# An opening of one block: side input first, the first condition pieces inside the preparation, and one ScalarE table set for logarithm and exponential

## The edit

The loads of the constants are issued inside the preparing block, the side input, `ones`, `wu` and `condT` first, on a semaphore of their own; the others follow, then the weights of layer 0, then the zero fill. The preparation waits for the early four alone. The other constants and the weights are waited for in a block behind the pieces, the zero fill in one behind layer 0. The first pieces run in the preparing block, behind the preparation, in both places where `alone` did it. `preload_act_table_set` loads one ScalarE table set that holds both functions, ahead of the pieces and at the head of both attentions that have pieces beside them. In a piece, ScalarE's exponential of the logarithm moves from step 2 to 3, and its four scalings of states from steps 1 to 4 to steps 2, 4, 5 and 6.

```diff
+EXP_AND_LN = "natural_log_exp_and_others"
...
-def load_constants(nc, m, d):
-    with Stage(nc, "start") as st:
-        loaded = st.sem("loaded")
-        pairs = [(m.xT, "xT"), (m.ident, "ident"), (m.ones, "ones"), (m.wu, "wu"), (m.condT, "condT"),
-             (m.ident_b, "ident_b"), (m.mask_causal, "mask_causal"), (m.mask_window, "mask_window"), (m.mask_turned, "mask_turned"),
-             (m.later, "later"), (m.slot, "slot"), (m.within, "within"), (m.first, "first"), (m.rank, "rank8")]
-        with nc.Block() as block:
+class Arrivals(Stage):
+
+
+
+    def __init__(self, nc, m, d, side):
+        super().__init__(nc, "arrivals")
+        self.m, self.d = m, d
+        self.first = [(side, "fsideT"), (m.ones, "ones"), (m.wu, "wu"), (m.condT, "condT")]
+        self.rest = [(m.xT, "xT"), (m.ident, "ident"), (m.ident_b, "ident_b"), (m.mask_causal, "mask_causal"),
+                     (m.mask_window, "mask_window"), (m.mask_turned, "mask_turned"), (m.later, "later"), (m.slot, "slot"),
+                     (m.within, "within"), (m.first, "first"), (m.rank, "rank8")]
+        self.zeros = self.sb("zeros", [P, 1024])
...
+    def issue(self, sp, weights):
+        for tile, name in self.first:
+            sp.dma_start(tile[:], self.d[name]).then_inc(self.early, 16)
+        for tile, name in self.rest:
+            sp.dma_start(tile[:], self.d[name]).then_inc(self.late, 16)
+        for (tile, source), loaded in zip(weights.pairs, weights.loaded):
+            sp.dma_start(tile, source).then_inc(loaded, 16)
+        sp.wait_ge(self.zeroed, 1)
+        n = self.m.routed_1.clear(sp, self.zeros, self.d["null_1"], self.filled)
+        n += self.m.routed_2.clear(sp, self.zeros, self.d["null_2"], self.filled)
+        self.n_filled = 16 * n
+
+    def arrive(self, weights):
+        with self.nc.Block() as block:
             @block.sync
             def _(sp):
-                for tile, name in pairs:
-                    sp.dma_start(tile[:], d[name]).then_inc(loaded, 16)
-                sp.wait_ge(loaded, 16 * len(pairs))
+                sp.wait_ge(self.late, self.n_late)
+                for loaded in weights.loaded:
+                    sp.wait_ge(loaded, 16)
+
+    def clear(self):
+        with self.nc.Block() as block:
+            @block.sync
+            def _(sp):
+                sp.wait_ge(self.filled, self.n_filled)
...
-    def prepare(self, clear, first):
+    def prepare(self, first, pieces, arrivals=None, weights=None):
+
 
         nc, m, d = self.nc, self.m, self.d
         kT, ek, ekv, dec, rest, eps = self.kT, self.ek, self.ekv, self.dec, self.rest, self.eps
+        self.done = self.counted = first
+        self.host(pieces)
         with Stage(nc, self.name + "_first") as st:
             dw, dw2 = st.sb("dw", [P, 2 * CONDS, CT]), st.sb("dw2", [P, 2 * CONDS, CT])
             tf, dfac = st.sb("tf", [P, B]), st.sb("dfac", [P, B])
-            zeros = st.sb("zeros", [P, 1024]) if clear else None
             total = st.ps("total", [P, B])
-            loaded, own_dve, capped, ek_ready, dw_ready, w_ready, tf_sum, tf_ready, zeroed, filled = (st.sem(n) for n in (
-                "loaded", "own_dve", "capped", "ek", "dw", "w", "tf_sum", "tf", "zeroed", "filled"))
+            loaded, own_dve, capped, ek_ready, dw_ready, w_ready, tf_sum, tf_ready = (st.sem(n) for n in (
+                "loaded", "own_dve", "capped", "ek", "dw", "w", "tf_sum", "tf"))
             with nc.Block() as block:
+                def arrived(eng):
+                    if arrivals is not None:
+                        eng.wait_ge(arrivals.early, arrivals.n_early)
+                    else:
+                        eng.wait_ge(loaded, 16)
+
                 @block.sync
                 def _(sp):
-                    sp.dma_start(kT[:], d["fsideT"]).then_inc(loaded, 16)
-                    if clear:
-                        sp.wait_ge(zeroed, 1)
-                        n = m.routed_1.clear(sp, zeros, d["null_1"], filled) + m.routed_2.clear(sp, zeros, d["null_2"], filled)
-                        sp.wait_ge(filled, 16 * n)
+                    if arrivals is not None:
+                        arrivals.issue(sp, weights)
+                    else:
+                        sp.dma_start(kT[:], d["fsideT"]).then_inc(loaded, 16)
+
+                @block.gpsimd
+                def _(pool):
+                    if arrivals is not None:
+                        arrivals.zero(pool)
 
                 @block.tensor
                 def _(pe):
+                    arrived(pe)
                     pe.matmul(total[:, :], m.ones[0:64, :], m.condT[:, :], start=True, stop=True).then_inc(tf_sum, 1)
-
-                @block.gpsimd
-                def _(pool):
-                    if clear:
-                        pool.memset(zeros[:, :], 0.0).then_inc(zeroed, 1)
 
                 @block.scalar
                 def _(act):
+                    arrived(act)
                     act.activation(dw[:, :, :], m.wu[:, 0, :, :], ACT.Exp).then_inc(dw_ready, 1)
                     act.wait_ge(dw_ready, 1)
                     act.activation(dw2[:, :, :], dw[:, :, :], ACT.Exp, scale=-1.0).then_inc(w_ready, 1)
@@ -169,16 +210,19 @@
                     act.activation(tf[:, :], total[:, :], ACT.Sigmoid).then_inc(tf_ready, 1)
                     act.wait_ge(capped, 1)
                     act.activation(ek[:, :, :], ek[:, :, :], ACT.Exp).then_inc(ek_ready, 1)
+                    act.preload_act_table_set(EXP_AND_LN)
+                    for step in range(self.steps()):
+                        self.scalar(act, step)
 
                 @block.vector
                 def _(dve):
                     own = Tally(dve, own_dve)
                     dve.memset(eps[:, 0:1], -LEAST)
                     dve.memset(eps[:, 1:2], LEAST)
-                    dve.wait_ge(loaded, 16)
+                    arrived(dve)
                     dve.tensor_scalar(ek[:, :, :], kT[:, :, :], 30.0, None, ALU.min).then_inc(capped, 1)
                     dve.wait_ge(tf_ready, 1)
-                    dve.tensor_scalar(self.minus[:, :], tf[:, :], -0.2, -0.8, ALU.mult, ALU.add)
+                    own.link(dve.tensor_scalar(self.minus[:, :], tf[:, :], -0.2, -0.8, ALU.mult, ALU.add))
                     own.link(dve.tensor_scalar(dfac[:, :], tf[:, :], 0.5, 0.5, ALU.mult, ALU.add))
                     dve.wait_ge(w_ready, 1)
                     for b in range(B):
@@ -189,7 +233,8 @@
                                                       op0=ALU.add, op1=ALU.mult))
                     dve.wait_ge(ek_ready, 1)
                     own.link(dve.tensor_tensor(ekv[:, :, :], ek[:, :, :], kT[:, :, :], ALU.mult))
-        self.done = self.counted = first
+                    for step in range(self.steps()):
+                        self.vector(dve, step)
...
-        if k < 3 and n:
+        if k in (0, 1, 3) and n:
             q = p - 1
             if k == 0:
                 act.wait_ge(self.s_den, q - base + 1)
@@ -280,9 +325,10 @@
             else:
                 act.wait_ge(self.s_log, q - base + 1)
                 act.activation(self.seed[:, :], self.seed[:, :], ACT.Exp, scale=-1.0).then_inc(self.s_seed, 1)
-        if 1 <= k < 5 and inside:
-            which, half = (k - 1) // 2, (k - 1) % 2
-            act.wait_ge(self.s_ahead, 4 * (p - base) + k)
+        if k in (2, 4, 5, 6) and inside:
+            at = (2, 4, 5, 6).index(k)
+            which, half = at // 2, at % 2
+            act.wait_ge(self.s_ahead, 4 * (p - base) + at + 1)
...
-    def alone(self):
-
-        with self.nc.Block() as block:
-            @block.vector
-            def _(dve):
-                for step in range(self.steps()):
-                    self.vector(dve, step)
-
-            @block.scalar
-            def _(act):
-                for step in range(self.steps()):
-                    self.scalar(act, step)
...
             @block.scalar
             def _(act):
+                if beside is not None:
+                    act.preload_act_table_set(EXP_AND_LN)
                 if not plain:
                     act.wait_ge(s_scales, 1)
...
             @block.scalar
             def _(act):
+                act.preload_act_table_set(EXP_AND_LN)
+
                 def keep_v(jobs):
                     for job in jobs:
...
-        load_constants(nc, m, d)
         with Gains(nc, m, d, "gains") as gains:
-            with weights_l0(nc, d) as w:
-                gains.prepare(True, 0)
-                gains.host(2).alone()
-                w.arrive()
+            with weights_l0(nc, d) as w, Arrivals(nc, m, d, gains.kT) as arrivals:
+                gains.prepare(0, 2, arrivals, w)
+                arrivals.arrive(w)
                 layer0(nc, m, d, w, gains)
+                arrivals.clear()
             with WideWeights(nc, d, "l1a") as w:
                 with weights_l0f(nc, d) as w_ffn:
                     w.start(*w.pairs)
...
             with Gains(nc, m, d, "gains4") as gains:
```

(21 more changed lines are left out.)

## The program it belongs to

```
def cond(r, k, v, w, u, time_emb):          # k = v = the side input, r = x
    tf = sigmoid(sum(time_emb, -1))
    decay = exp(-exp(w)) * (0.5 + 0.5 * tf)
    ek = exp(minimum(k, 30)); ekv = ek * v
    nf, df = forward scans  a = a * decay + ekv_t,  b = b * decay + ek_t
    nb, db = the same scans backward
    euk = exp(minimum(u + k, 30))
    num = nf + nb - ekv + euk * v
    den = df + db - ek + euk
    return sigmoid(r) * (num / maximum(den, 1e-8)) * (0.8 + 0.2 * tf)
```

## Baseline

| | |
|---|---|
| time, median of 3 (lowest to highest) | 1712.79 us (1710.78 to 1727.09) |
| the profiled execution: time, span | 1704.38 us, 1703.1 us |
| TensorE busy in the span | 1061.4 us, 62% |
| VectorE busy | 981.6 us, 58% |
| ScalarE busy | 619.4 us, 36% |
| GpSimd busy | 350.0 us, 21% |
| mean share of the DMA engines and VectorE busy, 12.3 to 56.5 us | 99%, 4.83 us |
| mean share of the DMA engines and VectorE busy, 56.5 to 99.8 us | 0%, 33.97 us |
| granted TensorE clock, mean | 0.835 of full speed |

### Profiler output for the unedited kernel

One profiled execution on the slowest core, in us unless ns is written; L12 is line 12 of the kernel. 1 busy time (PEld: TensorE's weight loads), 2 busy tenths in 40 slices (PEclk: granted clock), 3 DMA queues, 4 the chain that ended last, 5 costly groups with the idle time before them and its releaser, 6 DMA issues. The chain is left out here.

```text
span 1703.1 us, 17508 instructions
## 1 busy us (share of the span) xinstructions
PE 1061.4 (62%) x5548; PEld 675.4 (40%) x5548; DVE 981.6 (58%) x1992; ACT 619.4 (36%) x1376; POOL 350.0 (21%) x288
## 2 busy tenths in 40 slices
PE   0027665388888888887486730515166785788865
PEld 0013433333455454554245530203055574555433
DVE  1654777425888898787373247574944432244256
ACT  1322557101566555657323414101022220144343
POOL 0000000002222222220006700340067771000022
PEclk9996889579999999999688975757579987799787
DMA  8300000300000100000237740006067775100000
GB/s 338 127 0 2 2 3 1 124 0 7 25 13 13 38 1 13 1 1 1 70 136 258 277 182 0 1 0 229 12 178 226 233 224 179 50 2 3 1 1 25
DMA packets 46493, 127.50 MB, mean 75 GB/s; under 512 B 8387, under 2 KB 14235, under 8 KB 44195
## 3 DMA queue, kind: packets, MB, share of 16 engines
q1 hardware_dynamic: 35651, 94.91, 16.2%
q0 software_dynamic: 10752, 31.47, 5.6%
HBM read 94.77 MB, written 31.85 MB: 74 GB/s over the span
## 5 line engine op out<-in xcount | busy, mean ns | idle before, releaser
L1253 POOL DMA_INDIRECT l_moe_got<-routed_rows,l_moe_get x96 | 99.4, 1036 | 248.3 <-DVE l_moe_get L1514 219.5
L1079 POOL TENSOR_TENSOR l_attn_k<-tok 128x512 f32<-128x512 f32 x32 | 51.6, 1613 | 368.5 <-DVE tok L1106 368.5
L1319 PE MATMUL l_moe_banks<-l_moe_xsT,l_moe_wt 128*88 128x128 f32 (+1 forms) x768 | 111.1, 293 | 0.0
L1528 DVE CAST l_moe_put<-l_moe_got 64x1 uint32<-64x1 f32 (+1 forms) x128 | 19.3, 151 | 155.9 <-ACT l_moe_half L1422 98.6
L1262 POOL DMA_INDIRECT routed_out<-l_moe_y,l_moe_put x96 | 95.8, 998 | 41.2 <-issue 23.2
L1319 PEld LDWEIGHTS l_moe_banks<-l_moe_xsT,l_moe_wt 128*88 128x88 f32 (+1 forms) x768 | 100.8, 184 | 0.5 <-issue 0.4
L1415 ACT ACTIVATE l_moe_xsT<-l_moe_banks 128x256 f32<-128x256 f32 x96 | 36.7, 383 | 176.5 <-PE l_moe_banks L1308 175.8
L1046 ACT ACTIVATE l_attn_probs<-l_attn_banks,l_attn_bias 128x128 f32<-128x128 f32 (+1 forms) x128 | 52.6, 417 | 116.7 <-DVE l_attn_bias L1117 116.6
L248 DVE TENSOR_TENSOR_SCAN gains_f<-gains_dec,gains_f 128x256 f32<-128x256 f32 x128 | 89.2, 756 | 0.3
L1106 DVE TENSOR_TENSOR tok<-l_attn_banks,l_attn_sin 64x512 f32<-64x512 f32 x128 | 88.1, 688 | 1.7
L1308 PE MATMUL l_moe_banks<-ident,l_moe_got 128*128 128x128 f32 x192 | 44.2, 315 | 68.2 <-DMA l_moe_got<-routed_rows,l_moe_get 67.8
(11 more groups left out here) (334 smaller groups left out, 2703.5 us busy)
## 6 DMA issues: line engine op xcount, KB each, us to landing
l_moe_wt<-in_l_w_e SPq DMA_DIRECT2D x64, 304.0 KB, 3.6
l_moe_wt<-in_l_w_e SPq DMA_DIRECT2D x32, 512.0 KB, 5.2
routed_out<-gains_first_zeros SPq DMA_DIRECT2D x28, 512.0 KB, 14.1
l_moe_wt<-routed_out SPq DMA_DIRECT2D x8, 1024.0 KB, 4.8
l_moe_wt<-routed_out SPq DMA_DIRECT2D x8, 768.0 KB, 6.0
gains_kT<-in_fsideT SPq DMA_DIRECT2D x2, 1024.0 KB, 6.4
l1a_w_q<-in_l_w_q SPq DMA_DIRECT2D x4, 512.0 KB, 5.3
l1a_w_k<-in_l_w_k SPq DMA_DIRECT2D x4, 512.0 KB, 6.9
```

Of the source, the lines that this page charges most:

```text
L1079: pool.tensor_tensor(qk["qk".index(kind)][:, u % 2, h, :], straight[:, n % 2, :], crossed[:, n % 2, :], ALU.add).then_inc(s_pos, 1)
L1253: pool.indirect_dma_start(got[:, u % RING, :], None, routed.rows, bass.IndirectOffsetOnAxis(ap=get[:, u:u + 1], axis=0)).then_inc(gathered ...
L1319: last = pe.matmul(banks[0:rows_i, 2 + u % 2, n * P:(n + 1) * P], wt[:, u % ring, at:at + rows_i], xsT[:, u % 2, ct, :], start=ct == 0, st ...
```

## Measured

Run time went down by 3.8%.

The changed kernel took 1650.12 us (median of 4 runs, 1647.63 to 1652.83) against 1713.62 us of the kernel before (4 runs, 1710.78 to 1727.09): 63.5 us less, a ratio of 0.9615 with a 95% interval of 0.9561 to 0.9669. The profiled executions are 1648.26 and 1704.38 us, with spans of 1647.0 and 1703.1 us, so the two traces differ by 56.1 us only. In the ratios and their intervals, not in the medians, executions more than 1.5% above the fastest of the same kernel are left out.

A forecast was written before the change was run, and what follows sets the result against it. VectorE's chain was taken as what everything behind it waits for, idle 30.76 us before the first scan. Gains of 40.5 + 4.8 + 1.5 + 6 = 52.8 us gave 1660 us, 1644 to 1676 in 8 of 10 cases.

The forecast's parts named there:

- main step: Opening: side input issued first and the fill's wait moved behind layer 0 let the first scan start earlier, 40.5 us gained.
- The opening's size: First scan starts near 16 instead of 56.55 us, with the early tensors arriving at 7 us: 40.5 us gained.
- The waits for the seed: Two opening pieces: VectorE's first wait (2.23 us) goes, the second (6.11 us) shrinks by 2.6: 4.8 us gained.
- The preparation before layer 2: Its two pieces gain as much, but ScalarE's first steps now wait for the side input: 1.5 us left.
- the dropped loads in the attentions: Two attentions with pieces beside them: most of the 25-odd dropped table loads are off the path; 6 us, an estimate.
- The forecast's way to a slower time: Earlier start costs 8% of TensorE's clock over the first 1000 us: matmuls grow about 57 us, 1714 us; slower 0.01.

The follow-up runs named there:

- the last two experiments: Changed kernel with 34 ScalarE copies delaying layer 0: 1686.12 us; kernel before, unedited, traced again: 1715.68 us; both against 1711.64 us of the kernel before.

## Looking back

### Why the prediction was right, and where its terms were off

The prediction was 1660 us, 1644 to 1676, and the time was 1650.1. Its main step was right. Of its four terms one was much too small, two were a little too small and one a little too large. The forecast was 9.9 us too high, and that one term was 9.8 us short; the time lies inside the range only because the range reached 16 us to either side.

**Main cause.** The kernel before held its first scan back to 56.55 us, because the preparation stood in one block with a zero fill that kept the DMA engines at 99% until 56.5 us, and the scans stood in the next block. Changed, the scans stand in the preparing block, the fill is waited for behind layer 0 and the side input is loaded first: the first scan starts at 13.86 us, and the weights of layer 0 at 52.80 instead of 99.85: 47 of the 63 us. With the pieces put back into a block behind the fill, and the side input left first in the queue, the first scan started at 53.73 us and the kernel took 1684.4 instead of 1650.1 us. So the earlier side input is worth 2.8 us while the fill is waited for. With the scans free of the fill it is worth more: the kernel before had the product ekv, the first scan's input, ready at 25.79 us, 11.9 us later than the changed kernel's first scan. The rest of the 63 us is for the most part the layer 1 attention, told below.

**The opening's size.** It was put at 40.5 us for the start of the scans, from an arrival of the early tensors at 7 us, 4.5 us of ScalarE's steps behind it and 4.3 us from there to the scan. It was 42.7: the tensors came at 6.25, and the first of the three table loads ran at 0.74 us, ahead of the wait, so ScalarE's exponential started 3.3 us after the arrival (9.52).

**The waits for the seed.** The seed is the reciprocal that ScalarE makes as exp(-ln(den)), and VectorE waits for it in each of the two opening pieces. Forecast were 4.8 us less; between the first scan and the weights of layer 0 the traces have 43.3 and 38.9 us, 4.4 less. The first wait, of 2.23 us, vanished and the second went from 6.11 to 3.55 us. These 2.56 us are two table loads of 1283 ns and nothing more. The Trainium skill, "ScalarE: Activation LUTs", section "What ACT_TABLE_LOAD costs", counts 2.66 us for a switch, a drain of 1380 ns with it. By that the wait would have fallen by 5.3 us; this trace shows 2.56, and the measurement decides. The same page's section "Table sets: the hidden batching unit" says that one shipped set holds both exp and ln; the trace agrees: between ln and exp there is no load left.

**The preparation before layer 2**, with the last two pieces. Forecast were 1.5 us less; from its first table load to the sigmoid the traces have 59.6 and 56.4 us, 3.2 less. The cost was real: the product ekv began 5.3 us after the arrival of the side input (971.39 - 966.12) instead of 3.3, since ScalarE's steps wait for the arrival. It was 2.0 us where 3.3 had been forecast, as here too the first of the table loads ran ahead of the wait (at 958.72). The stage that holds this preparation became only 0.6 us shorter between the two traces.

**The step that failed: the dropped loads in the attentions, forecast at 6 us because ScalarE and VectorE were not full.** In the layer 1 attention alone the table set and the new order of steps were worth 13 to 16 us. The stage took 448.1 to 448.8 us in the three traces without them (two of the kernel before, one with the new opening alone), and 431.9 to 435.4 us in the five with them. At an equal granted clock of 0.93 it took 448.8 and 435.4 us. VectorE's busy time was 360 us in all; its wait for ScalarE's exponentials was 50.3 and 50.4 us without the set, 29.6 to 30.7 with it. The stage is a loop between engines, and their busy shares don't tell what a saving in it is worth. VectorE gives the bias, ScalarE the exponential, VectorE the reciprocal, ScalarE the scaling, TensorE the transpose. What stands in ScalarE's queue when the bias comes delays the loop. The timeline of the kernel before has such a place, with a table load:

```profile
536.12 1.28 ACT L1046 ACT_TABLE_LOAD   x1
...
536.62 0.17 DVE L1117 TENSOR_SCALAR l_attn_bias<-l_attn_top 128x2 f32<-128x2 f32 x1
...
537.41 0.37 ACT L1046 ACTIVATE l_attn_probs<-l_attn_banks,l_attn_bias 128x128 f32<-128x128 f32 x1
...
538.36 0.17 DVE L1121 RECIPROCAL l_attn_rtot<-l_attn_total 128x2 f32<-128x2 f32 x1 [1.58 <-ACT l_attn_probs L1046]
```

The bias is there at 536.79, the load ends at 537.40, and the exponential starts at 537.41: 0.6 of the load's 1.28 us fall on the loop. In a place of the changed kernel where nothing stands in the queue the exponential follows the bias by 0.04 us:

```profile
488.14 0.17 DVE L1154 TENSOR_SCALAR l_attn_bias<-l_attn_top 128x2 f32<-128x2 f32 x1
...
488.35 0.37 ACT L1083 ACTIVATE l_attn_probs<-l_attn_banks,l_attn_bias 128x128 f32<-128x128 f32 x1 [1.06 <-DVE l_attn_bias L1154]
```

The longest waits hold more than loads. In one of them the kernel before had two loads, the logarithm and exponential of the seed and two pairs of ScalarE's scalings of the states in the queue:

```profile
691.86 1.28 ACT L279 ACT_TABLE_LOAD   x1
...
692.61 0.17 DVE L1117 TENSOR_SCALAR l_attn_bias<-l_attn_top 128x2 f32<-128x2 f32 x1
...
695.12 1.28 ACT L282 ACT_TABLE_LOAD   x1
696.41 1.06 ACT L282 ACTIVATE gains_seed<-gains_seed 128x1024 f32<-128x1024 f32 x1
697.38 0.89 ACT L288 ACTIVATE gains_f<-gains_f,gains_rest 128x255 f32<-128x255 f32 x2
698.17 0.35 ACT L1046 ACTIVATE l_attn_probs<-l_attn_banks,l_attn_bias 128x128 f32<-128x128 f32 x1
...
699.09 0.17 DVE L1121 RECIPROCAL l_attn_rtot<-l_attn_total 128x2 f32<-128x2 f32 x1 [5.73 <-ACT l_attn_probs L1046]
```

The exponential starts 5.4 us after the bias. At the same point of the changed kernel the loads are gone, and the seed's exponential and one pair of scalings stand in later steps, so 0.8 us are left:

```profile
653.99 0.17 DVE L1154 TENSOR_SCALAR l_attn_bias<-l_attn_top 128x2 f32<-128x2 f32 x1
...
654.92 0.39 ACT L1083 ACTIVATE l_attn_probs<-l_attn_banks,l_attn_bias 128x128 f32<-128x128 f32 x1
...
655.89 0.17 DVE L1158 RECIPROCAL l_attn_rtot<-l_attn_total 128x2 f32<-128x2 f32 x1 [1.15 <-ACT l_attn_probs L1083]
```

The sixteen loads that are gone from this stage are 20.5 us (16 x 1283 ns), the wait fell by 19.6 and the stage by 15.8. The set and the order of the steps were changed together in every run, so how the gain parts between them was not measured; the last place shows that the order has a share in it. In the layer 0 attention the set was worth nothing that can be measured: without it there the kernel took 1648.0 us, with it 1650.1.

**TensorE's clock.** The forecast's way to a slower time was that an earlier start costs clock, 8% of it for 57 us, which it added up to 1714 us; 1660 and 57 are 1717. The two traces seemed to bear it out, with 228.1 us at 0.69 in the layer 0 attention instead of 215.5 at 0.78. But a second trace of the kernel before has 235.6 us at 0.68 in that stage, and the changed kernel with layer 0 begun 37.4 us later took 36.0 us more, so waiting bought hardly any clock. Over 12 executions with the early start and 78 with a late one the clock behind the opening is the same 0.821 (an estimate from each execution's mean). By the 11 us that go with 0.01 of it (below), an effect of the early start of some 5 us (twice the standard error) could still hide in the spread of these executions, but not one of 57. Taking the two stages that differ by chance out of the difference of the traces (56.1 + 12.6 - 5.5) leaves 63.2 us. The medians differ by 63.5, and by 60.8 against another 19 runs of the kernel before, so that closer agreement than some 3 us is luck.

### What to carry to other kernels

A wait at the end of a block is paid by everything behind the block: look in the timeline for the idle time that such a wait ends, and ask which work in the next block needs what is waited for. Where engines hand work round in a loop, count a saving in an engine's queue by the wait that the next engine has for it (here 19.6 us less wait went with 15.8 us less time), not by that engine's busy share. Before a stage's difference between two traces is explained, trace the same kernel twice.

### What the runs showed of the hardware

The granted TensorE clock of one kernel differs from execution to execution. Over the 19 runs of the kernel before beside the last two experiments, the mean clock lay between 0.817 and 0.846 and the time between 1731.11 and 1691.91 us; worked out over the 19, the correlation of the two is -0.91, and 0.01 of clock goes with 11 us. In the traces it falls on single stages: the layer 0 attention was granted 0.68 or 0.78 of full speed, means of stretches at 1.2 and at 2.4 GHz (in the changed kernel, 100 to 105 us was granted 0.50 and 150 to 155 us 1.00), and took 235.6 or 215.5 us. The Trainium skill, "TensorE: Matmul & The Clock Gate", section "Part 1: The HAM clock gate", puts the clock down to how busy the array has been of late, and calls the ramp to full clock variable from run to run, with a penalty under 1% of a typical kernel span. The runs agree that the clock varies from run to run. The spread of their times is not the cost of one ramp, and it is larger: 39 us over those 19 runs, 2.3% of the time.
